# Attention of a vision tower: scaling the second softmax on GpSimd instead of VectorE, between pieces of the query spreading

### What does this kernel compute?

```python
q1, k1, q2, k2, v = heads(x @ Q1_w.T), heads(x @ K1_w.T + K1_b), ..., heads(x @ V_w.T)   # 8 heads of 16
a1 = softmax(einsum('bhqd,bhkd->bhqk', q1, k1) / scale)
a2 = softmax(einsum('bhqd,bhkd->bhqk', q2, k2) / scale)
lam = exp(lambda_q1 * lambda_k1) - exp(lambda_q2 * lambda_k2) + 0.2
attn = a1 - lam.reshape(1, H, 1, 1) * a2
o = einsum('bhqk,bhkd->bhqd', attn, v)
```

### What does the change do?

The eleven scalings of an image's second softmax move from VectorE (`combine`) to GpSimd (a new `scale`), in place and in the same buffers. The spreading of the queries is cut into pieces, and the scalings of the four steps stand between them. VectorE's wait for the scaled slot, ahead of each combining instruction, stays; its wait for the factor goes to GpSimd.

```diff
@@ gpsimd
-            def spread(b, u):
-                wait_count(pool, s_qe, 1, b, 1)
-                wait_count(pool, s_s, UNITS, b - 2, UNITS)
-                for a in range(A):
-                    pool.tensor_tensor(qm[u][:, a, 0:H, :], ...)
-                    for i, heads in enumerate(TAILS):
-                        ...
-                ins.then_inc(s_qm, 1)
+            def spread(u, a, h0, h1):
+                n = h1 - h0
+                return pool.tensor_tensor(qm[u][:, a, h0:h1, :], qf[u][:, a, 0:KA].unsqueeze(1).broadcast_to([128, n, KA]),
+                                          hmask[:, h0:h1].unsqueeze(2).broadcast_to([128, n, KA]), ALU.mult)
+            def spread_tails(u, a):
+                for i, heads in enumerate(TAILS):
+                    ...
+                return ins
+            def scale(b, j):
+                wait_count(pool, s_fac, STEPS, b, j + 1, met=s_const)
+                for s, t in enumerate(slots_of(j)):
+                    pool.tensor_scalar(prob[:, j, 1, s, :], prob[:, j, 1, s, :], rcp[:, 1, t:t + 1], 1.0,
+                                       ALU.mult, ALU.mult).then_inc(s_sc, 1)
             def body(b, i, u):
-                if not (isinstance(b, int) and b + 2 >= B):
+                more = not (isinstance(b, int) and b + 2 >= B)
+                scale(b, 1)
+                if more:
                     fetch(b + 2, u)
-                    spread(b + 2, u)
+                    wait_count(pool, s_qe, 1, b + 2, 1)
+                    wait_count(pool, s_s, UNITS, b, UNITS)
+                    spread(u, 0, 0, H)
+                scale(b, 2)
+                if more:
+                    spread_tails(u, 0)
+                    spread(u, 1, 0, H // 2)
+                scale(b, 3)
+                if more:
+                    spread(u, 1, H // 2, H)
+                    spread_tails(u, 1).then_inc(s_qm, 1)
                     wrap(b + 2, u)
+                if not (isinstance(b, int) and b + 1 >= B):
+                    scale(b + 1, 0)
@@ vector
             def combine(b, j):
-                wait_count(dve, s_fac, STEPS, b, j + 1)
-                for s, t in enumerate(slots_of(j)):
-                    dve.tensor_scalar(prob[:, j, 1, s, :], prob[:, j, 1, s, :], rcp[:, 1, t:t + 1], None, ALU.mult)\
-                        .then_inc(s_sc, 1)
                 wait_count(dve, s_t, FLIPS, b - 1, slots_of(j)[-1] // 2 + 1)
```

More of the change, by code:

```diff
@@ L633, in fetch @@
                 pool.tensor_copy(xc[u][:, 0:NT], xt[:, ds(b * NT, NT)]).then_inc(s_xc, 1)
-            def spread(b, u):
-                wait_count(pool, s_qe, 1, b, 1)
-                wait_count(pool, s_s, UNITS, b - 2, UNITS)
-                for a in range(A):
-                    pool.tensor_tensor(qm[u][:, a, 0:H, :], qf[u][:, a, 0:KA].unsqueeze(1).broadcast_to([128, H, KA]),
-                                       hmask[:, :].unsqueeze(2).broadcast_to([128, H, KA]), ALU.mult)
-                    for i, heads in enumerate(TAILS):
[L642 to L646, removed]
-                ins.then_inc(s_qm, 1)
+            def spread(u, a, h0, h1):
[4 more added lines that the diff above has]
+                for i, heads in enumerate(TAILS):
+                    n, hs = len(heads), slice(heads[0], heads[-1] + 1, heads[1] - heads[0])
+                    ins = pool.tensor_tensor(
+                        qm[u][:, a, H + i, 0:n * KB].rearrange("p (h n) -> p h n", n=KB),
+                        qf[u][:, a, KA:NT].unsqueeze(1).broadcast_to([128, n, KB]),
+                        hmask[:, hs].unsqueeze(2).broadcast_to([128, n, KB]), ALU.mult)
+                return ins
[4 more added lines that the diff above has]
+                                       ALU.mult, ALU.mult).then_inc(s_sc, 1)
             def wrap(b, u):
@@ L661, in _ @@
             for b in range(2):
-                spread(b, b)
+                wait_count(pool, s_qe, 1, b, 1)
+                for a in range(A):
+                    spread(b, a, 0, H)
+                    ins = spread_tails(b, a)
+                ins.then_inc(s_qm, 1)
                 wrap(b, b)
+            scale(0, 0)
             rounds(pool, B, 2, 2, body)
```

### What did one profiled run look like?

How to read it: one execution, slowest core, us unless ns; L and a number is a source line. 1 busy time by engine, 2 the same in 40 slices (tenths; PEclk the granted TensorE clock), 3 DMA queues, 4 the chain that set the end, 5 groups by cost and what they waited for, 6 DMA issues and landing times. The chain is left out here.

```text
span 1924.0 us, 46187 instructions
## 1 busy us (share of the span) xinstructions
PE 1444.6 (75%) x11607; PEld 1285.8 (67%) x11607; DVE 1485.6 (77%) x4944; ACT 1175.2 (61%) x4747; POOL 1000.8 (52%) x1208
## 2 busy tenths in 40 slices
PE   4786669999999999999999998434332139999600
PEld 3776658888888888888888887323332128888500
DVE  4998929999999999999999998766675613333267
ACT  3567548888888888888888887211221027766400
POOL 2444344454443443544434432187878747777553
PEclk7988869999999999999999999555555569999855
DMA  4110000000000000000000000211111213333276
GB/s 143 59 44 17 1 8 2 1 0 0 0 0 0 0 0 0 0 0 0 0 0 0 0 0 5 91 35 38 37 36 36 59 44 102 101 93 97 67 178 163
DMA packets 70147, 70.11 MB, mean 36 GB/s; under 512 B 12597, under 2 KB 60810, under 8 KB 69952
## 3 DMA queue, kind: packets, MB, share of 16 engines
q1 hardware_dynamic: 46616, 41.57, 7.8%
q0 software_dynamic: 12544, 22.29, 3.9%
q10 hardware_dynamic: 10920, 5.54, 1.1%
HBM read 40.43 MB, written 29.88 MB: 37 GB/s over the span
## 5 line engine op out<-in xcount | busy, mean ns | idle before, releaser
L824 ACT ACTIVATE a_prob<-a_bs,a_nmax 128x169 f32<-128x169 f32 x1408 | 546.4, 419 | 115.3 <-DVE a_nmax L881 113.7
L639 POOL TENSOR_TENSOR a_qm<-a_qf,a_hmask 128x1024 f32<-128x1024 f32 x128 | 248.5, 1942 | 492.8 <-ACT a_qf L796 492.8
L700 PE MATMUL a_bs<-a_kf,a_qm 128*128 128x169 f32 x2816 | 473.0, 316 | 0.6 <-ACT a_prob L824 0.6
L700 PEld LDWEIGHTS a_bs<-a_kf,a_qm 128*128 128x128 f32 x2816 | 407.6, 189 | 40.5 <-issue 36.5
L906 DVE SCALAR_TENSOR_TENSOR a_att<-a_prob,a_rcp 128x169 f32<-128x169 f32 x704 | 341.7, 538 | 0.0
L881 DVE TENSOR_REDUCE a_nmax<-a_bs 128x3 f32<-128x507 f32 (+1 forms) x512 | 315.9, 617 | 11.9 <-PE a_bs L700 11.8
L824 ACT ACTIVATION_READ_ACCUMULATOR a_prob<-a_bs,a_nmax 128x1 f32 x1408 | 314.7, 224 | 0.0
L1092 POOL DMA_INDIRECT routed_rows<-r_rows,r_slot x208 | 220.7, 1061 | 72.7 <-issue 71.5
L1507 DVE COPY e_wc<-k_weights 128x512 f32 x184 | 80.8, 439 | 199.9 <-PE e_yp L1457 118.7
L1524 POOL DMA_INDIRECT expert_rows<-e_ys,e_xin x184 | 182.8, 993 | 67.3 <-issue 44.5
L899 DVE TENSOR_SCALAR a_prob<-a_prob,a_rcp 128x169 f32<-128x169 f32 x704 | 189.6, 322 | 6.8
(11 more groups left out here) (184 smaller groups left out, 2664.2 us busy)
## 6 DMA issues: line engine op xcount, KB each, us to landing
e_xin<-routed_rows SPq DMA_DIRECT2D x184, 64.5 KB, 1.8
c_yin<-expert_rows SPq DMA_DIRECT2D x8, 1352.0 KB
t_raw_p<-in_x_dram SPq DMA_DIRECT2D x16, 338.0 KB
out_dram<-c_res ACTq DMA_DIRECT2D x8, 676.0 KB
t_raw_d<-in_x_dram SPq DMA_DIRECT2D x16, 312.0 KB
k_weights<-in_w_dram SPq DMA_DIRECT2D x1, 4096.0 KB, 13.4
routed_rows<-r_rows,r_slot POOLq DMA_INDIRECT x208, 2.4
expert_rows<-e_ys,e_xin POOLq DMA_INDIRECT x184, 2.2
```

Source lines behind the costliest of these rows:

```text
L639: pool.tensor_tensor(qm[u][:, a, 0:H, :], qf[u][:, a, 0:KA].unsqueeze(1).broadcast_to([128, H, KA]), hmask[:, :].unsqueeze(2).broadcast_to ...
L700: ins = pe.matmul(bs[n % 4][:, s * NT:(s + 1) * NT], qm[u][:, a, t, :], kf[u][:, a, k0:k0 + NT], start=True, stop=True)
L824: ins = act.activation(prob[:, j, a, s, :], bs[n % 4][:, s * NT:(s + 1) * NT], ACT.Exp, bias=nmax[:, a, t:t + 1], accum_out=rsum[:, a, t:t ...
```

### What were the times without the change?

| | |
|---|---|
| measured, median of three | 1931.53 us |
| span of the profiled execution | 1924.0 us |
| TensorE busy | 1444.6 us (75%) |
| VectorE busy | 1485.6 us (77%) |
| ScalarE busy | 1175.2 us (61%) |
| GpSimd busy | 1000.8 us (52%) |

### What happened to the run time?

The edit cost 8.8% of the run time.

The changed kernel took 2100.06 us (median; 2097.75 to 2100.71) against 1930.06 us for the kernel before on the same chip: a ratio of 1.088, 95% interval 1.0863 to 1.0897, slower by 170 us. Its profiled execution has a span of 2098.0 us.

What follows compares the result with a forecast made beforehand. TensorE was taken as a floor near 14.2 us an image; step losses against spared blocking gave a net loss near 0.7 us an image, times 64 images: 45 us, so 1976 us, range 1912 to 2070.

Steps and rivals of the forecast that it cites:

- the exclusion of the two engines: VectorE's combining and GpSimd's scaling cannot run at once; a step then loses about 0.7 us, 2.8 us an image.
- The handover to GpSimd and back: In each step's scaling, passing work from VectorE to GpSimd and back adds an estimated 0.3 us.
- The spreading partly beside the reductions, so that less of VectorE is blocked: GpSimd's spreading falls partly beside VectorE's reductions, sparing some of the 1.0 us and 1.7 us blocked today.
- GpSimd's scaling, 350 to 400 ns: One tile's scaling on GpSimd, estimated from its 326 ns copy; a step's 0.74 us of scaling becomes about 1.1 us.
- A step even, or 0.7 us lost to exclusion: Attention step: even if combining overlaps the next slot's scaling (0.67 us back); about 0.7 us lost if the engines exclude each other.
- TensorE as the floor, 14.2 us an image: Attention stage: TensorE, busy all 284.00 us for 20 images with no listed wait for another engine, bounds an image near 14.2 us.
- The way to a faster kernel that the forecast named, 1915 us: Scaling overlaps combining fully, spreading hides behind reductions, TensorE closes up about 0.25 us an image; chance of faster 0.25.

### Why was the prediction wrong?

The forecast was 1976 us, within 1912 to 2070 us; the measured time was 2100 us. A loss was forecast and a loss came, but the direction came out right by luck. The loss was to come from slower scaling, handovers and the exclusion of the two engines; with all of these in place and only GpSimd's order changed, the kernel took 1926.46 us, against 1930.02 us for the kernel before. The reason given, and with it the size, was wrong.

**The main cause, which the forecast lacks.** GpSimd works its queue in order, and the change puts the scaling of step 2 (the third of four, counted from 0) behind the first piece of spreading for the image two ahead. That piece needs queries which ScalarE evicts only after the exponentials of step 3, at 807.45 to 807.91 us, while the factor for step 2's scaling is there at 806.14 us. GpSimd idles for 3.11 us, spreads for 1.90 us, and only then scales, so VectorE waits 4.02 us in every image. This closes a loop: eviction of the queries, spreading, scaling, combination, the maximum of the next image's first step, its exponentials, and through ScalarE's queue on to the next eviction. The loop takes 16.97 us, of which 4.55 us lie between the end of the eviction and the next exponentials; an image took 14.27 us before. With only GpSimd's order changed, step 2's scaling ahead of that wait and all eleven scalings still on GpSimd, the kernel took 1926.46 us, no longer than before. With only step 2's scaling on GpSimd, behind the wait, it took 2087.91 us. With nothing moved and only the wait added to VectorE's step 2, it took 2224.55 us.

The Trainium skill, in PSUM — Partial Sum Buffer, section Engine vs sequencer instructions, says that the queues of ScalarE, VectorE and GpSimd are strictly first in, first out. The trace agrees: GpSimd stood idle at 806.14 us with a scaling ready behind a spreading that was not, and did it only at 809.96 us.

**The step that failed.** The handover to GpSimd and back was put at 0.3 us in each step, as if GpSimd were free whenever a factor is ready; the wait of a scaling behind the spreading was put at nothing. In three of the four steps this holds: VectorE resumes about 0.6 us after the lambda product, the first slot's scaling included. In step 2 the wait is 4.02 us. The trace of the kernel before had the answer (start us, us, instruction, idle time before it):

```profile
796.22 0.73 DVE L899 TENSOR_SCALAR a_prob<-a_prob,a_rcp 128x169 f32<-128x169 f32 x3
...
797.64 0.46 ACT L796 ACTIVATE a_qf<-a_bx 128x338 f32<-128x338 f32 x1
...
798.27 1.90 POOL L639 TENSOR_TENSOR a_qm<-a_qf,a_hmask 128x1024 f32<-128x1024 f32 x1 [7.90 <-ACT a_qf L796]
...
812.54 1.90 POOL L639 TENSOR_TENSOR a_qm<-a_qf,a_hmask 128x1024 f32<-128x1024 f32 x1 [7.89 <-ACT a_qf L796]
```

GpSimd's spreading waited 7.9 us in every image for the evicted queries, which harmed nobody while nothing stood behind it, and VectorE's scaling of step 2 (796.22 us) ran before those queries were there. The sum added durations and never asked when each piece's input arrives.

**The spreading partly beside the reductions, so that less of VectorE is blocked.** This came true, and did not matter. The two-column lambda product took 372 ns in place of 1150 ns, and the two combinations of the last step 1.62 us (at 813.99 us) in place of 2.40 us, while VectorE had 99 of 284 us idle.

**GpSimd's scaling, 350 to 400 ns.** It took 431 ns, against 323 ns on VectorE. The size was off by 31 ns at the least. Over 11 scalings of 64 images that is 22 us if all of it counted; the kernel with only GpSimd's order changed, at the same 431 ns, shows that in that order none of it did.

**A step even, or 0.7 us lost to exclusion.** Nearer to even. From step 0 to step 1, where GpSimd is free, it takes 3.2 us in the changed kernel (combinations at 800.58 and 803.80 us), and took 3.0 us before (805.35 and 808.36 us). The three combinations stretch from 1.00 to 1.36 us beside the scalings. The first of the three starts with its tile ready and still takes 0.53 us beside the next scaling (803.80 us), against 0.39 us before (808.36 us), so it is slowed; whether the others are too, or only follow GpSimd's pace of about 0.4 us a tile, was not separated. Beside spreading they do stand still: in the kernel with the wait alone, three took 2.91 us beside a 1.90 us piece.

The Trainium skill, in SBUF — State Buffer, section Who interferes with whom, says that a VectorE instruction with two SBUF inputs contends with a GpSimd instruction that reads SBUF, and that one with at most one SBUF input outside the two-port modes does not. The trace agrees for the spreading: the combinations stretch, and a three-slot reduction of a PSUM tile takes 0.67 us both beside a spreading piece (811.75 us) and with GpSimd idle (801.79 us).

**TensorE as the floor, 14.2 us an image.** Borne out, though no run made TensorE's own work shorter to test it. In the kernel with only GpSimd's order changed VectorE idles for 55 of 350 us and TensorE for none, and the time is that of before within the interval (0.9954 to 1.0005). The way to a faster kernel that the forecast named, 1915 us with TensorE's stream closing up, is not seen there: a gain of 0.25 us an image would have shown as 0.8%.

### What carries over to other kernels?

Before work is put into another engine's queue, set down for every neighbour in that queue when its input arrives, not only how long it takes: an idle time in front of an instruction is free only while nothing urgent stands behind it. In the trace, that is the idle time before the engine's instructions and what ended it; here the 7.9 us before the spreading were room for scalings only in front of the wait. And an engine that looks full need not be worth relieving: here TensorE had no idle time and waited for nobody, and VectorE, busy for 281.88 of 284 us before, could idle for 55 of 350 us without the time falling.

### What did the runs show of the hardware?

GpSimd's copy of a 128x169 tile took 326 ns in the kernel before and 418 ns in the changed one, where it runs beside VectorE's combinations (804.56 us in the timeline above). With only step 2's scaling on GpSimd, where it runs beside no combination (809.13 us), it took 330 ns. So a price read from a row in one place was too low for another. The scaling's 431 ns holds a smaller part of this kind: the first of a step's three, with VectorE idle, took 0.41 us (803.36 us).

In the kernel with the wait alone, the granted TensorE clock averaged 0.90 from 640 to 990 us, against 1.00 in the other kernels. Windows of it show when:

```profile
815.00:817.00 2.00, 0.00 (x0) 0.00 (x0) 2.00 (x2) 0.00 (x0) 2.00 (x3) 1.00 0.00 0
817.00:819.00 2.00, 1.33 (x15) 1.13 (x15) 1.97 (x7) 0.83 (x5) 0.72 (x2) 1.00 0.00 0
819.00:822.00 3.00, 2.75 (x12) 2.52 (x10) 2.96 (x10) 3.00 (x15) 0.28 (x2) 0.57 0.00 0
```

TensorE stood idle for 2.69 us, up to 817.67 us; the clock was still granted in full (2.4 GHz) in the window of the idle time and the next one, and fell to 0.57, mostly the level of 1.2 GHz, in the third, when TensorE was busy again. One image later, after 2.77 us idle up to 836.78 us, it was down in the window in which the idle time ended (0.61 from 836 to 838 us). After the change, with an idle time of 1.19 us, it stayed at 1.00.
